# Computing only the two chosen experts, with rows sorted by expert in DRAM

**Profiler page.** One profiled execution on the slowest core, in us unless ns is written; L12 is line 12 of the kernel. 1 busy time (PEld: TensorE's weight loads), 2 busy tenths in 40 slices (PEclk: granted clock), 3 DMA queues, 4 the chain that ended last, 5 costly groups with the idle time before them and its releaser, 6 DMA issues.

```text
span 1929.3 us, 30567 instructions
## 1 busy us (share of the span) xinstructions
PE 1800.9 (93%) x11137; PEld 1610.4 (83%) x11137; DVE 1176.4 (61%) x3496; ACT 772.9 (40%) x1428; POOL 777.4 (40%) x812
## 2 busy tenths in 40 slices
PE   5999999999998499999699999999999999999988
PEld 4887888888887499998598988989888888889988
DVE  6554555444443466777566767677676675767754
ACT  4555665555553333332133323334233332432443
POOL 2000000000000366677775655666566666557600
PEclk8999999999999799999899999999999999999999
DMA  7665777655553574444443332433434333233300
GB/s 215 228 232 208 273 285 293 248 207 213 222 222 126 207 277 142 141 147 130 128 125 103 105 120 81 131 105 106 122 87 129 105 107 104 89 114 113 109 17 17
DMA packets 113877, 295.68 MB, mean 153 GB/s; under 512 B 18106, under 2 KB 73778, under 8 KB 104406
## 3 DMA queue, kind: packets, MB, share of 16 engines
q1 hardware_dynamic: 75200, 189.27, 26.6%
q0 software_dynamic: 38528, 104.46, 18.8%
HBM read 162.70 MB, written 130.96 MB: 152 GB/s over the span
## 4 chain that ended last, share of the span: by engine, by line
PE 84%; DVE 7%; DMA 3%; issue 2%; POOL 2%; SPq 1%; ACT 1%; DVEq 0%; ACTq 0%
PE bank L51 21%; PE bank L53 21%; PE bank L52 21%; PE bank L1333 15%; PE bank L1322 2%; POOL plain L581 2%; DMA messages<-plain 2%; PE bank L1398 1%; DVE plain L947 1%; PE bank L1226 1%; SPq L479 1%; DVE plain L980 1%; PE bank L1438 1%; DMA plain<-messages,idxT 1%; PE bank L1201 1%
## 5 line engine op out<-in xcount | busy, mean ns | idle before, releaser
L581 POOL DMA_INDIRECT plain<-messages,idxT x784 | 766.6, 978 | 1048.8 <-issue 869.5
L51 PE MATMUL bank<-parts 128*128 128x512 f32 (+2 forms) x2232 | 816.4, 366 | 74.5 <-DVE plain L980 34.6
L53 PE MATMUL bank<-parts 128*128 128x512 f32 (+2 forms) x2232 | 789.5, 354 | 0.0
L52 PE MATMUL bank<-parts 128*128 128x512 f32 (+2 forms) x2232 | 788.7, 353 | 0.0
L51 PEld LDWEIGHTS bank<-parts 128*128 128x128 f32 x2232 | 428.9, 192 | 129.1 <-issue 58.6
L53 PEld LDWEIGHTS bank<-parts 128*128 128x128 f32 x2232 | 427.9, 192 | 55.3
L52 PEld LDWEIGHTS bank<-parts 128*128 128x128 f32 x2232 | 429.4, 192 | 46.5
L1333 PE MATMUL bank<-plain 128*128 128x128 f32 x3136 | 391.5, 280 | 21.7 <-DMA plain<-messages,idxT 18.0
L1333 PEld LDWEIGHTS bank<-plain 128*128 128x128 f32 x3136 | 376.9, 196 | 28.5 <-DMA plain<-messages,idxT 20.6
L1152 ACT ACTIVATE plain<-bank,small 128x512 f32<-128x512 f32 (+1 forms) x208 | 135.1, 663 | 385.9 <-PE bank L53 367.5
L654 DVE TENSOR_SCALAR plain<-bank,plain 128x256 f32<-128x256 f32 x392 | 171.1, 478 | 163.6 <-PE bank L53 109.9
(11 more groups left out here) (150 smaller groups left out, 943.0 us busy)
## 6 DMA issues: line engine op xcount, KB each, us to landing
messages<-plain SPq DMA_DIRECT2D x48, 2048.0 KB, 6.8
parts<-xnT_scratch SPq DMA_DIRECT2D x20, 1024.0 KB, 5.4
xnT_scratch<-parts SPq DMA_DIRECT2D x98, 128.0 KB, 3.3
plain<-messages,idxT POOLq DMA_INDIRECT x784
w_parts<-parts SPq DMA_DIRECT2D x32, 256.0 KB, 2.4
parts<-w_parts SPq DMA_DIRECT2D x4, 2048.0 KB, 20.2
plain<-in_x SPq DMA_DIRECT2D x48, 128.0 KB, 7.1
plain<-in_x SPq DMA_DIRECT2D x10, 512.0 KB, 4.7
```

The costliest lines, as they stand in the source:

```text
L51: e.matmul(out, left(0), right(0), start=start, stop=False)
L52: e.matmul(out, left(0), right(1), start=False, stop=False)
L53: return e.matmul(out, left(1), right(0), start=False, stop=stop)
L581: e.indirect_dma_start(msg[:, b % SLOTS, j, :], None, table_rows, bass.IndirectOffsetOnAxis(idxT[:, j, b:b + 1], 0)).then_inc(s_gather[b % ...
```

**Old kernel.**

| what | us |
|---|---|
| median of 3 runs | 1930.43 (1928.16 to 1931.66) |
| profiled execution, its time | 1931.63 |
| its span | 1929.3 |
| TensorE busy | 1800.9 |
| VectorE busy | 1176.4 |
| GpSimd busy | 777.4 |
| ScalarE busy | 772.9 |
| 784 gathers: first and last start | 644.0 and 1826.0 |

**Reference program.**

```python
xn = _layernorm(x)
# per edge: row src of xn times the matrix of its relation (16), weighed by norm and a gate, summed by dst (100000 edges), relu
x = x + _L0_gnn_ref(xn, ...) + _L0_mix_ref(xn[None], ...)[0]
tokens = _layernorm(x)
logits = tokens @ router_w.T                    # 8 experts
rw, re = jax.lax.top_k(softmax(logits), 2)
rw = rw / jnp.maximum(rw.sum(-1, keepdims=True), 1e-12)
combine = zeros((N, 8)).at[arange(N)[:, None], re].set(rw)
out = tokens
for e in range(8):
    h = gelu(tokens @ w1[e] + b1[e])            # w1[e], w2[e]: 256 x 256
    y = h @ w2[e] + b2[e]
    out = out + combine[:, e:e + 1] * y
x = x + out
```

**Modification.** The groups are cut into four segments (5, 4, 3 and 1 groups, so 20, 16, 10 and 3 tiles). Each normalized row is scattered twice into a table in DRAM, behind the rows of its first and its second expert, at a place found by ranking with two matmuls (`rank`) and a running count (`place`). When a segment is complete, `plan` works out for each block of 256 sorted rows where it starts and which expert it has, and the ends of the experts' rows are padded with zeros. The number of blocks is fixed at the most that a segment could need: 27, 23, 17 and 10, 77 in all. A block loads its rows and its expert's weights and biases from DRAM by addresses in registers (2306 words, 9.2 KB, on each of 128 partitions), is transposed, goes through both products, and is stored in a second table. When all blocks of a segment are stored, the two products of each row are fetched back by two indirect DMAs a tile and added with their weights. The list of steps is made by a loop that puts one batch, one step of a group and one fetch in each turn, and blocks while a running estimate of TensorE's time is below that of GpSimd's; after the last batch each turn has one block. Biases and zeroed spare rows are written to DRAM in the first half.

```diff
-READY = 12
 MB = 5
 SLOTS, HOTS = 4, 3
+ROWS = 2 * P
+STARTS = (0, 5, 9, 12, 13)
+X_RING, W_RING, Y_RING = 3, 3, 3
 
...
+    SEGMENTS = len(STARTS) - 1
+    assert STARTS[-1] == GROUPS
+    seg_of = [s for s in range(SEGMENTS) for _ in range(STARTS[s], STARTS[s + 1])]
+    tokens = [min(START[STARTS[s + 1]] * P, N) - START[STARTS[s]] * P for s in range(SEGMENTS)]
+    BLOCKS = [(2 * n + X * (ROWS - 1)) // ROWS for n in tokens]
+    FIRST_BLOCK = [sum(BLOCKS[:s]) for s in range(SEGMENTS + 1)]
+    block_seg = [s for s in range(SEGMENTS) for _ in range(BLOCKS[s])]
+    MOST = max(-(-n // ROWS) for n in tokens)
+    CAP = ROWS * (-(-N // ROWS) + SEGMENTS)
+    SPARE, NOWHERE = X * CAP, X * (CAP + ROWS)
+    WL = 4 * KH * D + KH + D
+
...
-    for g in range(GROUPS):
-        for x_ in range(X):
-            nxt = (g, x_ + 1) if x_ + 1 < X else (g + 1, 0)
-            step = 2 * x_ - 2
-            if nxt[0] < GROUPS:
-                order.append(("up", *nxt))
-            if x_ == 0:
-                order.append(("bias", g))
-            if g + 1 < GROUPS and 0 <= step < READY:
-                ready(g + 1, step)
-            share()
-            if x_ == 0:
-                order.append(("y_add", g, X))
-            if nxt[0] < GROUPS:
-                order.append(("weigh", *nxt))
-            order.append(("down", g, x_))
-            if g + 1 < GROUPS and 0 <= step + 1 < READY - 1:
-                ready(g + 1, step + 1)
-            share()
-            order.append(("y_add", g, x_))
-            if g + 1 < GROUPS and step + 1 == READY - 1:
-                ready(g + 1, READY - 1)
-        order.append(("store", g))
...
+    spent = {"PE": 0.0, "POOL": 0.0}
+    steps, opened, planned, back_next = [], 0, 0, 0
+    n_x = n_w = n_turn = n_up = n_down = 0
+    to_add, scattered = [], []
+
+    def put(step, pe=0.0, pool=0.0):
+        order.append(step)
+        spent["PE"] += pe
+        spent["POOL"] += pool
+
+    def feed():
+        nonlocal n_x, n_w
+        while n_x < planned and n_x < n_turn + X_RING:
+            put(("load_x", n_x))
+            n_x += 1
+        while n_w < planned and n_w < n_down + W_RING:
+            put(("load_w", n_w))
+            n_w += 1
+
+    def tick():
+        nonlocal n_turn, n_up, n_down
+        turn, up_, down_ = n_turn < planned, n_up < n_turn, n_down < n_up
+        if turn:
+            put(("turn_block", n_turn), 0.7)
+        if up_:
+            put(("up", n_up), 1.5)
+        if down_:
+            put(("down", n_down), 1.5)
+        n_turn, n_up, n_down = n_turn + turn, n_up + up_, n_down + down_
+        feed()
+        return turn or up_ or down_
+
+    def go_on():
+        nonlocal steps, opened, opened_to, planned
+        if not steps and opened < GROUPS and len(closed) >= enough(opened):
+            g = opened
+            opened += 1
+            steps = [("mix", g, 0), ("mix_back", g, 0), ("mix", g, 1), ("mix_back", g, 1), ("norm", g), ("turn_norm", g, 0)]
+            steps += [("turn_norm", g, 1)] * (SIZE[g] > 2) + [("route", g), None, ("rank", g), ("place", g), ("scatter", g)]
+            steps += [("plan", seg_of[g])] * (g + 1 in STARTS)
+            opened_to = g + 1
+        if not steps:
+            return False
+        step = steps.pop(0)
+        if step:
+            put(step, 1.2, 2.5 * SIZE[step[1]] if step[0] == "scatter" else 0.0)
+            if step[0] == "plan":
+                planned = FIRST_BLOCK[step[1] + 1]
+                feed()
+        return True
+
+    def take_back():
+        nonlocal back_next
+        if to_add and (len(to_add) > 1 or back_next == TILES):
+            t = to_add.pop(0)
+            put(("back_add", t))
+            put(("store_out", t))
+        ready_tiles = max(START[STARTS[s]] for s in range(SEGMENTS + 1) if FIRST_BLOCK[s] <= n_down)
+        if back_next < ready_tiles:
+            put(("back", back_next), 0.0, 2.5)
+            to_add.append(back_next)
+            back_next += 1
+
+    while len(closed) < BATCHES or steps or opened < GROUPS or n_down < planned or back_next < TILES or to_add:
+        if len(closed) < BATCHES:
+            spent["PE"] += 1.75
+            spent["POOL"] += 5.0
+            more()
+        go_on()
+        if len(closed) < BATCHES:
+            while spent["PE"] + 3.7 < spent["POOL"] and tick():
+                pass
+        else:
+            tick()
+        take_back()
...
+        expert_dram = nc.dram_tensor("expert_parts", [X, P, WL], F32, kind="Internal").ap()
+        sorted_x = nc.dram_tensor("sorted_x", [NOWHERE + ROWS, D], F32, kind="Internal").ap()
+        sorted_y = [nc.dram_tensor(f"sorted_y{s}", [BLOCKS[s] * ROWS, D], F32, kind="Internal").ap() for s in range(SEGMENTS)]
...
+        expert = parts_b.carve(W_RING, WL)
+        x_p = parts_b.carve(2, 2, KH, ROWS)
+        h_p = parts_b.carve(2, 2, KH, ROWS)
...
+            def load_x(n):
+                s = block_seg[n]
+                if n == FIRST_BLOCK[s]:
+                    last_g = STARTS[s + 1] - 1
+                    e.wait_ge(s_planned, s + 1)
+                    e.wait_ge(s_scatter[last_g % 2], scatters[last_g])
+                    if last_g:
+                        e.wait_ge(s_scatter[(last_g - 1) % 2], scatters[last_g - 1])
+                    e.wait_ge(s_pad, 16 * X * (s + 1))
+                _, (where[n],) = nc.values_load_multi_w_load_instructions(
+                    plans[0:1, n, 0:1], engines=[e.engine], min_val=0, max_val=NOWHERE - ROWS,
+                    skip_runtime_bounds_check_because="a block begins at a row of an expert")
+                _, (which_expert[n],) = nc.values_load_multi_w_load_instructions(
+                    plans[0:1, n, 1:2], engines=[e.engine], min_val=0, max_val=X - 1,
+                    skip_runtime_bounds_check_because="it is the lesser of it and the last expert")
+                if n >= X_RING:
+                    e.wait_ge(s_turn_block, n - X_RING + 1)
+                e.dma_start(block_x[:, n % X_RING, :, :], sorted_x[bass.ds(where[n], ROWS), :].rearrange(
+                    "(j p) o -> p j o", p=P)).then_inc(s_block_x[n % X_RING], 16)
+
+            def load_w(n):
+                if n >= W_RING:
+                    e.wait_ge(s_y, n - W_RING + 1)
+                e.dma_start(raw(expert[:, n % W_RING, :]), expert_dram[bass.ds(which_expert[n], 1), :, :].rearrange(
+                    "a p w -> p (a w)")).then_inc(s_expert[n % W_RING], 16)
+
...
+                elif step == "plan":
+                    s = a[0]
+                    e.wait_ge(s_planned, s + 1)
+                    for i in range(X):
+                        _, (row,) = nc.values_load_multi_w_load_instructions(
+                            pads[0:1, s, i:i + 1], engines=[e.engine], min_val=0, max_val=SPARE,
+                            skip_runtime_bounds_check_because="an expert's rows end before the spare ones")
+                        e.dma_start(sorted_x[bass.ds(row, ROWS), :].rearrange("(j p) o -> p j o", p=P),
+                                    zeros[:, :].unsqueeze(1).to_broadcast([P, 2, D])).then_inc(s_pad, 16)
...
+                elif step == "down":
+                    n = a[0]
+                    e.wait_ge(s_y, n + 1)
+                    s, row = block_seg[n], (n - FIRST_BLOCK[block_seg[n]]) * ROWS
+                    e.dma_start(sorted_y[s][row:row + ROWS, :].rearrange("(j p) o -> p j o", p=P),
+                                block_y[:, n % 2, :, :]).then_inc(s_store_y[n % 2], 16)
...
+                elif step == "scatter":
+                    g = a[0]
+                    e.wait_ge(s_slots, g + 1)
+                    if g in STARTS and g:
+                        e.wait_ge(s_pad, 16 * X * STARTS.index(g))
+                    e.wait_ge(s_x3, START[g + 1])
+                    for k in range(SIZE[g]):
+                        for i in range(2):
+                            t = START[g] + k
+                            e.indirect_dma_start(sorted_x, bass.IndirectOffsetOnAxis(slots[:, i, t:t + 1], 0),
+                                                 x3[:, g % 2, k, :], None).then_inc(s_scatter[g % 2], 16)
+                elif step == "back":
+                    t = a[0]
+                    s = seg_of[PLACE[t][0]]
+                    done = FIRST_BLOCK[s + 1]
+                    e.wait_ge(s_back_slots, s + 1)
+                    for i in range(2):
+                        e.wait_ge(s_store_y[i], 16 * len(range(i, done, 2)))
+                    if t >= Y_RING:
+                        e.wait_ge(s_back_add, t - Y_RING + 1)
+                    for i in range(2):
+                        e.indirect_dma_start(back_y[:, t % Y_RING, i, :], None, sorted_y[s],
+                                             bass.IndirectOffsetOnAxis(back_slots[:, i, t:t + 1], 0)).then_inc(s_back[t % Y_RING], 16)
...
+            def take_y(n):
+                e.wait_ge(s_down, n + 1)
+                if n >= 2:
```

(189 more changed lines are left out.)

478 lines of the change are left out of this document (221 added, 257 removed).

**Predicted.** GpSimd's queue was to become the limit, stopped by bursts of blocks: last gather at 1847 us without bursts, plus about 130 + 110 us, so near 2090, then 200 us of tail. Sum about 2290 us, range 2120 to 2420.

**Outcome.** New time over old: 1.2746, so slower.

The changed kernel takes 2459.94 us (median of 9 runs, 2447.16 to 2468.06), the kernel before 1928.94 us (10 runs): a ratio of 1.2746, with a 95% interval of 1.2723 to 1.2769. It is about 530 us slower, and lies above the range that was predicted.

What follows compares the result with a forecast made beforehand.

Steps and rivals of the forecast that it cites:

- the sign: Whole kernel: slower than before, chance 0.90, against 0.08 for faster and 0.02 for the same.
- the stops of GpSimd's queue: Second half: 27, then 23 blocks stand between two batches; GpSimd, only 4 batches (20 us) ahead, then stops.
- The price of a block: Each 256-row block: 4.5 to 5.2 us, the upper figure from its bytes at 332 GB/s, above its 3.1 us of matmuls.
- the tail: After the last gather: 27 blocks (140 us) plus plan, last group and fetches (60 us), 200 us against 103 before.
- That TensorE would cease to be the limit: Second half: with 77 blocks replacing 104 expert passes, TensorE falls behind GpSimd as the limit.
- the 300 us that the prediction took off TensorE: Expert matmuls: 104 passes of 5.2 us become 77 blocks of about 3.1 us, sparing TensorE some 300 us of work.
- That each scatter and fetch costs 1.25 us of GpSimd's queue: GpSimd's queue: each added indirect DMA takes 0.95 us plus 0.30 us between; 86 + 72 precede the last gather.
- The bursts: Between batches near 107 and 156: 27 and 23 blocks at 4.5 to 5.2 us cost about 130 + 110 us.
- The two terms of 20 us: Within each burst: 20 us added for plan, pads and scatter, 20 us taken off for GpSimd's lead of 4 batches.
- The rest of the sum: Last gather without bursts: 1178 us of issues from 644 us, plus 25 us lost in the first 356 us, gives 1847.
- The strongest counter-case: Second half: bursts overlap GpSimd's queue, last gather ends at 1847, tail is 75 us: 1922 us; faster given 0.08.

**Why the prediction was wrong.**

The prediction had the sign and the stops of GpSimd's queue, and gave 2290 us, in a range of 2120 to 2420; the kernel took 2459.94 us. The price of a block, a term of both the stops and the tail, was too low (4.5 to 5.2 us, measured 6.9). Of the 170 us that the sum was off, 106 are in the stops and 47 in the tail, where 27 blocks at 6.9 us are 186 us and not 140; that is why the time lies outside.

**The main cause.** The changed kernel puts all blocks of a segment (27, then 23) in one place of the list, between two of TensorE's sums of batches. GpSimd, which issues every gather, stands still there for 187.6 and 157.9 us: the first fetch of the blocks' products is next in its queue, and the four message buffers are full until TensorE's next sum. With at most one block in each turn, and nothing else changed, the kernel took 2205.09 us: 255 of the 530 us lost are this placing. A part of it, and of the tail, is the weights that each block loads: without them the changed kernel took 2310.21 us, 150 less, and the one with at most one block a turn 2080.34 us, 125 less. The other large parts are the 158 scatters and fetches on the same queue (198 us, against 168 us of waiting for TensorE that went away) and a tail longer by 143 us.

**That TensorE would cease to be the limit: right.** In the stretch from 1000 to 1200 us TensorE was busy 116 of 200 us, while GpSimd issued 159 indirect DMAs at 1.26 us. The kernel before with half of its experts' matmul work left out, and nothing added, took 1780.5 us: even for free the saved matmuls are worth 150 us, not the 270 that TensorE is spared by an estimate from their count. GpSimd (153 issues in 200 us), VectorE (167 us busy) and TensorE (175) then stand close together. In the changed kernel the 300 us that the prediction took off TensorE don't show in its busy time, which fell by 64 us (1800.9 to 1737.2): its granted clock fell too, from 0.976 to 0.833 over the whole.

**That each scatter and fetch costs 1.25 us of GpSimd's queue: right.** 158 of them precede the last gather, 198 us. With the bursts spread and the weights not reloaded, leaving out one fetch in two (36 issues before the last gather, 45 us of the queue) let the last gather start 36 us earlier, and the kernel took 2035.04 us in place of 2080.34. The 1.25 us are issuing time: an indirect DMA of 128 KB landed 2.7 us after its issue and the next one was issued in between. The Trainium skill says on its page "Perfetto Trace Analysis", section "DMA Instruction — SWDGE (GPSIMD)", that the profile's end of such a DMA is the end of making its descriptors and not of the transfer; the trace agrees, with 0.95 us of instruction against 2.7 us to landing.

**The price of a block: the step that failed.** The bursts were put at 240 us and took 346. A block was priced at 4.5 to 5.2 us, by its bytes at the highest rate seen before (1.68 MB at 332 GB/s is 5.1 us; for the lower end no row was given). In the bursts it took 6.9 us (187.6 / 27, 157.9 / 23), while the DMA queues had a share of 0.70 at 249 GB/s. So the mean rate did not hold it. The matmuls of a block were put at 3.1 us and kept TensorE busy for 4.4 (105.11 us for 675 matmuls in the first burst, 28 a block), at 0.82 of its clock. The two terms of 20 us, added for plan, padding and scatter and taken off for GpSimd's lead, did cancel: from TensorE's last sum at 1266 us GpSimd went on issuing for 25 us. The first block's product came 33 us after that sum, so the last 8 of these are in the hole, within the 6.9 us a block.

What held a block is a round through its three weight buffers. The chain of waits of the changed kernel, its longest pieces from one block's product to that of the block three later, and the start of the next round (start, duration, what; L1226 is VectorE's addition of the bias, L601 the sync queue's reading of a block's expert, L53 a product, L1673 the transposes, L1419 and L1424 the activation and its high part):

```profile
1306.79 0.61 DVE late L1226
1308.12 0.49 SPq L601
1309.35 6.51 DMA parts_b<-expert_parts
1315.90 0.58 PE bank L53
1320.90 0.44 PE bank L1673 x4
1323.19 0.48 ACT late L1419
1323.69 0.63 ACT parts_b L1424
1324.38 0.57 issue
1324.95 0.69 DVE late L1226
1326.38 0.71 SPq L601
1327.87 7.47 DMA parts_b<-expert_parts
```

VectorE adds the bias of one block's product, only then may the sync queue load the weights of the block three later, they land 6.5 us afterwards, and then TensorE goes through the products of this block and of its neighbours, in the order of the list: 18.2 us from one L1226 to the next on this chain, for three blocks, 6.1 us each. Over the whole burst, from the first L1226 at 1306.7 us to the last at 1475.3, it is 6.5 us a block, and 6.9 with the first filling and the last storing. TensorE waited 63 us of this hole for weights. The load's median from issue to landing was 6.4 us for 1153 KB. The Trainium skill's page "DMA: Bandwidth & Descriptors", section "Measured (HBM→SBUF, 128 partitions, SWDGE, issued from GpSimd)", has 6.15 us for 1 MB, as the busy time of the DMA engines alone, for DMAs issued from GpSimd; the trace's 6.4 us is close to it, though it runs from issue to landing, and for loads of the sync queue.

The waiting has a price of its own. Matmuls of the same shape in one round, 2.5 us apart:

```profile
1318.83 0.21 PE bank L53
...
1321.34 0.12 PE bank L53
```

From 1316 to 1320 us, just after TensorE had waited for the weights, its granted clock was 0.50, the lower of its two levels (1.2 and 2.4 GHz); from 1320 to 1323 us it was 0.97. What the lower level cost in all was not tested.

With only a block's biases loaded anew, and not its weights, a block in a burst took 5.1 us and the kernel 2310.21 us: 1.8 of the 6.9 us are the bytes of the weights. The rest is the fixed part of the round, which stays with a small load, and the chain of transpose, two products, activation and splits; it was not taken apart further.

**The tail: too small.** 200 us were forecast behind the last gather and 247 came; 27 blocks remain there, and the same low price was used for them. Without reloading 186 us remained. TensorE was busy 133 of the 247 us, at 0.75 of its clock, which with two levels (1.2 and 2.4 GHz) is half the time at the lower one.

**The rest of the sum** nearly held: the last gather without bursts was put at 1847 us, and 2212.0 us less the two stops is 1866. The difference is a first gather that starts 11 us later, which the prediction put at nothing, and 34 us of other waiting in place of 25. (The second burst stands behind 159 batches and not near 156, which changes nothing in the sum.) With one block a turn and no reloading it came at 1878.7 us, with 48.5 us of waiting in its 942 issues.

**The strongest counter-case**, that the blocks overlap the queue and the kernel is faster at 1922 us, did not come about even with the bursts spread and the weights not reloaded: 2080.34 us, 150 above before. Of those, 53 us are up to the last gather (198 for the added issues and 9 of a later start, less 154 of waiting that is gone) and 97 us behind it.

**What to carry to other kernels.**

Before taking work off the busiest engine, count what the next one needs for the whole stage at its best pace: here GpSimd's gathers left room for at most 202 us, and the change then added 198 us to that same queue. In a list that all engines walk, a run of one engine's steps that is longer than the buffers let the next engine run ahead (here four batches) stops that engine for the rest of the run, however well the averages balance; put such steps apart. A block that loads its weights anew through few buffers is priced by the round through the buffers (landing, products, release), not by bytes over the highest rate.

**What was not expected of the hardware.**

- The price of an indirect DMA on GpSimd's queue hardly depends on its direction or table: medians of 0.946 us for the gathers and the fetches, 0.971 or 0.972 us for the scatters, with 0.30 us until the next, in every run that has them; 128 rows of 1 KB in 1.25 us are at most 105 GB/s.
- The DMA queues moved 249 GB/s at a share of 0.70 in the first burst, where blocks ran alone, and 319 GB/s at 0.90 when blocks and gathers ran together. So 249 GB/s was not what the queues could give at most.
- TensorE's granted clock fell when it had pauses: 0.76 in the stretch from 1000 to 1200 us, where it was busy 58% of the time in the changed kernel, and 0.98 in a stretch where blocks and batches kept it 98% busy. In the stretch from 1000 us this did not slow GpSimd's queue, which kept 1.26 us an issue. In the bursts the same matmul took 0.21 us at the lower level and 0.12 at the higher, within the chain that set the time. It also makes busy shares of the two kernels hard to compare.
